# A transformer step in a software pipeline: the product of the batch's values moved ahead of the weighing

**Profile.** One profiled execution on the slowest core, in us unless ns is written; L12 is line 12 of the kernel. 1 busy time (PEld: TensorE's weight loads), 2 busy tenths in 40 slices (PEclk: granted clock), 3 DMA queues, 4 the chain that ended last, 5 costly groups with the idle time before them and its releaser, 6 DMA issues.

```text
span 401.7 us, 8452 instructions
## 1 busy us (share of the span) xinstructions
PE 325.9 (81%) x2823; PEld 206.2 (51%) x2823; DVE 280.6 (70%) x740; ACT 196.1 (49%) x524; POOL 191.1 (48%) x269
## 2 busy tenths in 40 slices
PE   1678989967999898988989998898999979886330
PEld 1556766743565464654656554565555535544210
DVE  4836688646546955867995896699589679748643
ACT  1242666444455456564554655455564545544210
POOL 4440133458545363348427634842862583342651
PEclk9959899998999999999999999999999999989655
DMA  9640000233443332222222232222223222000000
GB/s 179 119 158 2 2 2 0 65 78 84 111 88 85 81 88 60 61 61 66 63 65 62 57 76 62 59 68 62 64 60 81 49 63 54 19 1 15 0 11 20
DMA packets 54492, 24.13 MB, mean 60 GB/s; under 512 B 31120, under 2 KB 53328, under 8 KB 54448
## 3 DMA queue, kind: packets, MB, share of 16 engines
q1 hardware_dynamic: 47472, 16.88, 18.5%
q0 software_dynamic: 2768, 3.72, 3.5%
q10 hardware_dynamic: 4208, 2.98, 2.8%
HBM read 4.59 MB, written 1.08 MB: 14 GB/s over the span
## 4 chain that ended last, share of the span: by engine, by line
DVE 30%; PE 28%; ACT 11%; issue 11%; POOL 10%; ACTq 3%; DVEq 0%; POOLq 0%
DVE mx L1311 6%; PE bank L1875 5%; POOL arena L701 4%; ACT o_flat L979 4%; DVE rest L1284 4%; ACTq L973 2%; PE bank L1888 2%; DVE o_flat L1392 2%; PE bank L1955 2%; PE bank L1672 2%; PE bank L1719 2%; PE bank L1861 2%; POOL parts L652 1%; DVE mparts L1318 1%; PE bank L1862 1%
## 5 line engine op out<-in xcount | busy, mean ns | idle before, releaser
L1311 DVE TENSOR_REDUCE mx<-bank 128x4 f32<-128x512 f32 (+1 forms) x96 | 63.5, 683 | 30.9 <-PE bank L1773 30.7
L979 ACT ACTIVATE o_flat<-bank 128x512 f32<-128x512 f32 x128 | 71.9, 589 | 21.5 <-PE bank L1862 21.5
L652 POOL TENSOR_TENSOR parts<-rest,parts 128x388 bf16<-128x388 f32 x32 | 29.9, 936 | 73.8 <-ACT parts L902 73.8
L1861 PE MATMUL bank<-masks_sb 128*128 128x512 bf16 x128 | 49.5, 387 | 3.2 <-ACT o_flat L979 3.1
L1862 PE MATMUL bank<-qstack,kstack 99*128 99x512 bf16 x128 | 49.2, 385 | 0.0
L1769 PE MATMUL bank<-masks_sb 128*128 128x512 bf16 x96 | 37.0, 385 | 7.3 <-DVE mx L1311 7.3
L898 ACT ACTIVATE parts<-bank 128x388 bf16<-128x388 f32 x32 | 15.8, 493 | 52.9 <-PE bank L1720 52.9
L1875 PE MATMUL bank<-o_flat,va 128*32 128x512 f32 x256 | 35.0, 619 | 6.9 <-ACT o_flat L979 6.8
L1773 PEld LDWEIGHTS bank<-kstack,qstack 96*128 96x128 bf16 x512 | 30.9, 98 | 14.8 <-issue 0.3
L1773 PE MATMUL bank<-kstack,qstack 96*128 96x128 bf16 (+1 forms) x512 | 38.0, 207 | 0.0
L1888 PE MATMUL bank<-k,o_flat 128*128 128x84 f32 x256 | 35.9, 283 | 0.8 <-DVE o_flat L1392 0.8
(11 more groups left out here) (313 smaller groups left out, 702.6 us busy)
## 6 DMA issues: line engine op xcount, KB each, us to landing
qstack<-parts SPq DMA_DIRECT2D x160, 64.0 KB, 2.3
kstack<-parts SPq DMA_DIRECT2D x160, 16.5 KB, 1.9
qstack<-parts POOLq DMA_DIRECT2D x32, 64.0 KB, 2.3
arena<-in_txt SPq DMA_DIRECT2D x4, 256.0 KB, 8.9
h1c<-arena SPq DMA_DIRECT2D x8, 124.0 KB
k<-in_c ACTq DMA_DIRECT2D x1, 922.5 KB, 4.6
out<-arena SPq DMA_DIRECT2D x6, 128.0 KB, 2.2
arena<-in_masks ACTq DMA_DIRECT2D x1, 646.0 KB, 5.9
```

The costliest lines, as they stand in the source:

```text
L652: pool.tensor_tensor(parts[b % BUFS][:, 2, :], rest[:], parts[b % BUFS][:, 1, :], ALU.subtract).then_inc(s_low, 1)
L979: act.activation(pT[:, n, :], banks[2 + n % 2][:, :], ACT.Exp).then_inc(s_ex, 1)
L1311: dve.tensor_reduce(dst, banks[k % 2][:, :].rearrange("p (a t) -> p a t", t=keys), axis=AX, op=ALU.max).then_inc(s_p1_free, 1)
L1861: pe.matmul(bank[:, :], ident_bf, mask_cols, start=True, stop=False)
```

**Old kernel.**

- median of 3 runs: 406.15 us (403.84 to 406.16)
- the profiled execution: 403.55 us, span 401.7 us
- TensorE (PE) busy: 325.9 us, 81% of the span
- VectorE (DVE) busy: 280.6 us, 70%
- ScalarE (ACT) busy: 196.1 us, 49%
- GpSimd (POOL) busy: 191.1 us, 48%
- granted TensorE clock: 0.94 of full speed
- chain that ended last: DVE 30%, PE 28%, ACT 11%, issue 11%, POOL 10%

**Computes.**

```python
sx = jnp.einsum('bsh,ndh->bnsd', x, hl_w) + hl_b[None, :, None, :]
q = jnp.einsum('bnsd,neod->bneso', sx, wq)
k = jnp.einsum('bnsd,nod->bnso', sx, wk)
v = jnp.einsum('bnsd,nod->bnso', sx, wv)          # project_values
scores = jnp.einsum('bnesd,bntd->bnest', q, k) * d ** 0.5 + causal
att = jax.nn.softmax(scores, axis=-1)
qkv = jnp.einsum('bnest,bntd->bnesd', att, v)     # weigh_b
...
gs = jax.nn.softmax(jnp.einsum('bnsf,nef->bnse', out, gate_w) + gate_b[None, :, None, :], axis=-1)
mixed = jnp.einsum('bnsed,bnse->bnsd', out.reshape(b, nh, s, ne, d), gs)
...
hn = layernorm(mixed + resid, ln_g, ln_b)
...
hx = jnp.where(pm, 0.0, fx @ fc1_w.T + fc1_b)     # c_first
hx = jax.nn.relu(hx)
hx = jnp.where(pm, 0.0, hx @ fc2_w.T + fc2_b)     # c_second
hx = layernorm(hx + fx, fnorm_g, fnorm_b)
```

**Patch.** The three lines that wait for bank 6 and issue the product of the current batch's values move from behind turn_max, in the middle of TensorE's step, to the head of the step, between the second block of pass1 and weigh_b. The order of the other engines stays as it is.

```diff
                 if 0 < s < B:
                     pass1(s, 0)
                     pass1(s, 1)
+                if s < B:
+                    before(s, 3, s_fxT)
+                    before(s, 4, s_biased)
+                    project_values(s)
                 if 0 <= s - 2 < B:
                     weigh_b(s - 2)
                 c_part(s, 4, c_first)
...
                     turn_out(s - 2)
                 if 0 < s < B:
                     turn_max(s)
-                if s < B:
-                    before(s, 3, s_fxT)
-                    before(s, 4, s_biased)
-                    project_values(s)
                 if 0 <= s - 1 < B:
                     pass2(s - 1, 2)
                 if 0 <= s - 1 < B - 1:
```

**After the run.** Run time went up by 2.6%.

The change made the kernel slower: 414.66 us median (413.0 to 416.07, 4 runs) against 405.0 us (402.06 to 406.16), a ratio of 1.0258 with a 95% interval of 1.021 to 1.0306. The profiled execution took 415.55 us, 12.0 us over that of before.

The account below looks back on a forecast made before the run. The prediction took the step as a chain of waits handed between VectorE (30%), TensorE (28%) and ScalarE (11%), with TensorE's work unchanged. Its terms, 5 + 1 - 3 = 3 us slower, gave 409 us, range 403.5 to 414.

Parts of the forecast that it names:

- The direction: Whole kernel: 3 us slower, at 409 us; chance of slower by over 1% 0.38, within 1% 0.48, faster 0.14.
- the first loss: Step after a group's first turn: product waits for fxT, weighing 0.9 us late, about 0.8 us lost six times, 5 us.
- the second: One step later: product waits for the biased copy, 0 to 0.4 us lost six times, 1 us.
- the gain: Product leaves the middle of the step for idle ahead of the weighing: 0.1 to 0.2 us a step, 2 to 4 us.
- VectorE as what stands behind the projection: Step after a group's first turn: VectorE, on the chain there, stands behind the late projection; part of the 5 us loss.
- a term that was left at nothing: TensorE's clock, whole kernel: the sum 5 + 1 - 3 has no term for it.

**Why the prediction was wrong.**

**What was predicted.** 409 us with a range of 403.5 to 414, as a sum: 5 us lost in the step after a group's first turn, 1 us in the step after its second layer, 3 us won in the other steps. Measured were 414.66 us, just above the range. The direction and the first loss held, the second is visible only in the trace, the gain did not exist, and a cost was missing: without the gain the sum is 412 us, and with some 3 us for the clock 415.

**The main cause.** The kernel works in groups of four steps. Of the 9.7 us that it lost, about 5 come from one step of each group, the step after the group's turn (its transposes, which ScalarE copies out as fxT); about 1 comes, by the trace, from the step behind it, and about 3, by an estimate, from TensorE's clock. In the step after the turn, six times in the kernel, the product of the values now stands ahead of the weighing (L1875) and waits for fxT, and behind the weighing is a row of work without slack: the group's first product, its relu, the projection of a later batch, and then TensorE's own work up to the next turn of the maxima (L1866, once in every step), in which it has no wait (3.60 us before, 3.51 us after). With the product moved in these six steps alone, the kernel took 410.58 us against 405.05 us (ratio 1.0139), and the time between two turns of the maxima grew there from 9.80 to 10.60 us. That is 0.8 us a time, 5 us in all, the size that was predicted. The prediction named VectorE as what stands behind the projection; its rows do not show that, and in the trace it is TensorE itself. The loss has two parts, which are shown apart. The waits alone, with the product left in its old place, made this interval 0.35 us longer (407.86 us against 404.47 us for the kernel). The product behind the weighing in this step, where it waits for nothing, and moved as in the change in the others, made it 0.48 us longer.

**Why the wait goes along.** The values share a PSUM bank with the group's turn, and the kernel lets the product write only once ScalarE has read the turn. The Trainium skill, "PSUM — Partial Sum Buffer", in "PSUM bank collisions raise a hardware error", says that such access is to be guarded by bank and quadrant, not by address, so other columns of the same bank would not end the wait. No run here shows that; the product in another bank wasn't tried.

**The second wait.** In the step after the group's second layer the product waits for ScalarE's copy of that layer with its bias. The prediction gave it 0 to 0.4 us a time, 1 us in all. The time between the turns of the maxima grew from 7.43 to 8.38 us, but the next shrank from 9.83 to 9.16 us: 0.28 us for both, within that. With the product moved in these six steps alone the kernel took 404.27 us (ratio 0.997, 0.9938 to 1.0002), no loss that can be measured. A step that starts late against work which sets the pace elsewhere is not a loss until one sees the next.

**The gain that was not there.** The step of the prediction that failed first is its gain, "2 to 4 us" for the middle of the step, from which the product was taken; measured, it is nothing. With the product moved only in the steps where it waits for nothing (the free steps), the kernel took 405.99 us against 405.05 us (ratio 1.0021, 0.9981 to 1.0061), and a group of four steps 34.57 us, as before (34.56). The product did fill idle time ahead of the weighing: TensorE's wait for the exponential there fell from 6.8 us over the kernel to 3.8 us with the product in the free steps alone, and to 2.1 us after the change. But the middle has waits of its own that end on VectorE and ScalarE, and they grew by what had left. With the product in the free steps alone, TensorE's wait for VectorE's split maxima ahead of their turn went from 0.45 to 0.71 us, and the wait for ScalarE's exponential behind that turn, where the product had stood, from 0.31 to 0.57 us: 0.26 us more each, about what the product takes there. In the step after the group's turn the change leaves another hole in the old place: 0.30 us of wait for VectorE's tail rows, where there was none before. The prediction counted 0.1 to 0.2 us a step because the middle mostly runs at ScalarE's pace; none of that came out at the end of the step.

**The missing term.** The second step that failed is a term that was left at nothing: the sum had no clock in it. At full clock the change costs 1.1 us a group (34.56 to 35.66 us), so 6 to 7 us in all; the profiled execution lost 12.0 us. In its steps between 150 and 350 us TensorE ran at half clock (1.2 instead of 2.4 GHz) in four stretches, and in none before. Interval by interval I estimate this at 5.3 us in that execution. Since the medians differ by 9.7 us, the clock's part in them is an estimate of 3 us. The runs agree: the four after the change had a mean granted clock of 0.917 to 0.933, eighteen of the kernel before in one series 0.931 to 0.944. Among these eighteen the time goes with the clock by some 6 us, from 401.72 us at 0.944 to 407.62 us at 0.931. And at nearly the same clock the difference is the 6 to 7 us of the groups, as far as single runs tell: the one run after the change at 0.933 took 413.0 us, the five of the kernel before at 0.931 and 0.932 took 405.46 to 407.62 us.

**What makes the clock fall** is not settled. All four falls of that trace stand at the same place of a group, 1.5 to 2.1 us after the turn of the maxima that had waited 0.7 to 0.9 us for VectorE, and TensorE was busy for 82 to 84% of the 10 us ahead. Ahead of the stretch that begins at about 297 us TensorE had, from 287 us on, only short waits, the longest 0.7 us, where the kernel before had the same waits with 0.4 and 0.3 us instead of 0.7 and 0.6. But the group that begins at 259.56 us has these waits too and kept the full clock. The kernel with the product moved in the free steps alone has the same longer waits around 290 us and stayed at full clock there, while it fell at 153, 327 and 344 us and still took the time of the kernel before. The kernel with the product moved only in the step after the turn and the one with the waits alone fell too, both at about 332 us and for 6.8 us. Three extra matmuls ahead of the new waits, in idle time, left four half-clock stretches, though shorter ones (14 us together instead of 24), at 411.57 us (1.0183, 1.0105 to 1.0261) against the change's 1.0258 (1.021 to 1.0306), which overlap. The Trainium skill, "TensorE: Matmul & The Clock Gate", in "A second HAM failure mode: psum-queue depth-cycling", describes a kernel whose frequent short idle between groups of matmuls makes the clock go back and forth. The trace agrees in so far as no wait of TensorE longer than 0.7 us stood in the 10 us ahead of the fall at 297 us; that many short ones are the cause was not shown.

**What to carry to other kernels.**

Before filling an idle slot with work that has waits of its own, look up when those waits end beside when the slot begins, and what stands behind the slot: here 0.35 us of wait and 0.48 us of work went straight through the relu and the projection to the next turn of the maxima. Filling idle time ahead of one wait wins nothing while the next waits in the step end on the same other engines: here it only moved the idle time. And leave room in the range for TensorE's clock: here it was lower in the runs after the change and, by my estimate, cost about half as much again, 3 us beside 6 to 7.

**What the runs showed that was not expected.**

- The same kernel spreads over 6 us (401.72 to 407.62 us in eighteen runs), and the granted clock goes with it (0.944 and 0.931).
- A stretch at half clock need not cost time: with the product moved in the free steps alone, TensorE ran at half clock for 3.4 us within the interval from 324.7 to 336.1 us, which took 11.35 us, against 11.37 us at full clock before the change.
- Matmuls added in idle time were free at full clock: three of 128x512 in two steps of each group left a group at 35.65 us, against 35.66 us without them.
- After the change half clock stood longest in the interval in which TensorE was idle most before it, that of the last group: 14.97 us at a mean clock of 0.66, against 11.37 us at full clock, in which TensorE was busy for 8.83 us.
